# A two-layer graph network on one core: the exponentials beside the weighted rows are written by ScalarE instead of GpSimd

### What is the reference?

```python
ex = jnp.exp(alpha - amax[dst])
denom = jax.ops.segment_sum(ex, dst, num_segments=n)
alpha = ex / (denom[dst] + EPS)
msg = (v[src] + e) * alpha[..., None]
out = jax.ops.segment_sum(msg, dst, num_segments=n)
out = out.reshape(n, H * C)          # H = 4 heads of C = 64
return out + x @ Ws + bs
```

### Which lines change?

The copy of a tile's exponentials leaves `weigh` on GpSimd and stands, as an activation with the function Copy, at the head of `carry` on ScalarE. ScalarE waits for its own copy before it overwrites row 0, and for its own exponential before the pass. Besides, three semaphores of an unrelated early step (`r_ends`, `r_cin`, `r_rows`) become one that counts to three, `r_bank`; only the first of its places is shown.

```diff
-        r_step, r_ends, r_cin, r_rows = sem("r_step"), sem("r_ends"), sem("r_cin"), sem("r_rows")
+        r_step, r_bank = sem("r_step"), sem("r_bank")
...
+        w_copied = sem("w_copied")
...
                     w = ex[:, t * H:(t + 1) * H]
-                    nc.gpsimd.tensor_copy(e_rhs[:, b, D:CW], w)
                     nc.gpsimd.tensor_tensor(e_rhs[:, b, 0:D].rearrange("p (h c) -> p h c", h=H),
...
                 nc.scalar.activation(ex[:, :], ex[:, :], ACT.Exp, scale=float(C) ** -0.5).then_inc(exp_done, 1)
 
+                act.wait_ge(exp_done, l + 1)
+
                 def carry(t):
                     if not 0 <= t < TILES:
                         return
                     u = l * TILES + t
+                    reused(act, c_tot, u, EB)
+                    nc.scalar.activation(e_rhs[:, t % EB, D:CW], ex[:, t * H:(t + 1) * H], ACT.Copy).then_inc(w_copied, 1)
+                    act.wait_ge(w_copied, u + 1)
                     act.wait_ge(weighed, u + 1)
                     if t:
                         act.wait_ge(c_tot, u)
```

More of the change, by code:

```diff
@@ L962, in last_slots @@
                 elif n == 1:
-                    dve.wait_ge(r_ends, 1)
+                    dve.wait_ge(r_bank, 1)
                     step = chain(dve, r_step, 3, 4)
@@ L969, in last_slots @@
                 elif n == 2:
-                    dve.wait_ge(r_cin, 1)
+                    dve.wait_ge(r_bank, 2)
                     nc.vector.tensor_copy(m_cin[:, :], T_BANK[0][0:TILES, 0:64]).then_inc(r_step, 1)
@@ L975, in last_slots @@
                 else:
-                    dve.wait_ge(r_rows, 1)
+                    dve.wait_ge(r_bank, 3)
                     nc.vector.tensor_scalar(dst_at[:, :], T_BANK[0][:, 0:TILES], float(SLOTS), None, ALU.add).then_inc(rows_known, 1)
@@ L1288, in last_slots @@
                 if n == 0:
-                    nc.tensor.transpose(T_BANK[0][:, 0:TILES], m_end[:, :], ident[0:TILES, 0:TILES]).then_inc(r_ends, 1)
+                    nc.tensor.transpose(T_BANK[0][:, 0:TILES], m_end[:, :], ident[0:TILES, 0:TILES]).then_inc(r_bank, 1)
                 elif n == 1:
-                    nc.tensor.matmul(T_BANK[0][0:TILES, 0:64], m_in[:, :], ident[0:64, 0:64], start=True, stop=True).then_inc(r_cin, 1)
+                    nc.tensor.matmul(T_BANK[0][0:TILES, 0:64], m_in[:, :], ident[0:64, 0:64], start=True, stop=True).then_inc(r_bank, 1)
                 else:
-                    nc.tensor.transpose(T_BANK[0][:, 0:TILES], r_last, ident[0:TILES, 0:TILES]).then_inc(r_rows, 1)
+                    nc.tensor.transpose(T_BANK[0][:, 0:TILES], r_last, ident[0:TILES, 0:TILES]).then_inc(r_bank, 1)
             for i in range(EDGE_STEPS):
```

### What did one profiled run look like?

The page is one execution under the profiler, slowest core; times in us unless marked ns, Lnnn a source line. Parts: engine busy times, 40 slices in busy tenths (PEclk is TensorE's granted clock), DMA queues, the critical chain, the costliest instruction groups (busy, mean ns, idle before and its releaser), DMA issues. The chain is left out here.

```text
span 2427.4 us, 46360 instructions
## 1 busy us (share of the span) xinstructions
PE 2130.9 (88%) x12226; PEld 1717.2 (71%) x12226; DVE 1938.7 (80%) x6669; ACT 1398.5 (58%) x3397; POOL 1432.2 (59%) x1510
## 2 busy tenths in 40 slices
PE   4999998999999998899999997667799999985553
PEld 4888887888888887788888786444477777762221
DVE  7999998999999998777777777788556665668997
ACT  4776776777777777566666564444333333324443
POOL 7888876887544443666666661434444444426886
PEclk9999999999999999899999999777799999995555
DMA  7665664665655544455555553688555555546674
GB/s 198 178 189 173 197 191 136 190 184 182 192 190 188 184 156 141 147 172 169 174 176 172 158 176 120 215 248 254 170 166 167 167 166 166 166 137 178 204 204 121
DMA packets 303029, 428.59 MB, mean 177 GB/s; under 512 B 47428, under 2 KB 204240, under 8 KB 302768
## 3 DMA queue, kind: packets, MB, share of 16 engines
q1 hardware_dynamic: 262768, 335.62, 44.2%
q0 software_dynamic: 40000, 90.00, 13.3%
HBM read 244.82 MB, written 182.53 MB: 176 GB/s over the span
## 5 line engine op out<-in xcount | busy, mean ns | idle before, releaser
L641 ACT ACTIVATE d_x<-d_x,d_rs 128x256 f32<-128x256 f32 x784 | 407.8, 600 | 93.6 <-DVE d_rs L845 93.6
L1347 PE MATMUL bank<-w_qs,e_inT 128*128 128x512 f32 (+1 forms) x1800 | 435.6, 383 | 0.0
L456 POOL TENSOR_TENSOR d_x<-d_x,b_all 128x1024 f32<-128x1024 f32 x98 | 241.2, 2461 | 201.0 <-DMA d_x<-in_x 199.9
L1410 PE MATMUL bank<-e_rhs,e_eq 128*128 128x260 f32 x400 | 205.9, 611 | 169.6 <-DVE e_z L1157 112.2
L1347 PE MATMUL bank<-w_kv,e_inT 128*128 128x512 f32 x1200 | 347.8, 425 | 0.0
L1212 PE MATMUL bank<-d_x1T,w_qs 128*128 128x512 f32 x1176 | 347.2, 441 | 0.0
L1233 PE MATMUL bank<-w_qs,d_hT 128*128 128x256 f32 x2352 | 346.4, 298 | 0.0
L1347 PEld LDWEIGHTS bank<-w_qs,e_inT 128*128 128x128 f32 x1800 | 308.3, 191 | 41.2
L1233 PEld LDWEIGHTS bank<-w_qs,d_hT 128*128 128x128 f32 x2352 | 311.2, 194 | 2.9 <-issue 0.8
L743 ACT ACTIVATE e_sv<-bank 128x256 f32<-128x256 f32 x200 | 77.2, 386 | 395.6 <-PE bank L1347 395.6
L1014 DVE TENSOR_TENSOR e_inT<-bank,e_inT 128x512 fp32r<-128x512 f32 x200 | 137.8, 689 | 209.2 <-ACT e_inT L707 205.0
(11 more groups left out here) (171 smaller groups left out, 4833.8 us busy)
## 6 DMA issues: line engine op xcount, KB each, us to landing
self_val<-e_sv SPq DMA_DIRECT2D x200, 256.0 KB, 2.6
c_in<-self_val SPq DMA_DIRECT2D x200, 256.0 KB, 3.7
d_x<-in_x SPq DMA_DIRECT2D x98, 512.0 KB
out<-d_x SPq DMA_DIRECT2D x97, 512.0 KB, 3.3
e_row<-in_dst_rows SPq DMA_DIRECT2D x300, 64.0 KB, 4.4
e_attr<-in_attr SPq DMA_DIRECT2D x100, 128.0 KB
z_table<-c_in SPq DMA_DIRECT2D x100, 128.0 KB, 4.6
z_table<-e_z SPq DMA_DIRECT2D x100, 128.0 KB
```

Of the source, the lines that this page charges most:

```text
L456: nc.gpsimd.tensor_tensor(v, v, b0_all[:, None, :].to_broadcast([P, J, D]), ALU.add).then_inc(x_biased, 1)
L641: last = nc.scalar.activation(v, v, ACT.Identity, bias=d_rs[:, 1, which, j:j + 1], scale=d_rs[:, 0, which, j:j + 1])
L1347: last = nc.tensor.matmul(out_, cols(e_inT[:, t % 2, d, :], first + kk), w[:, p, kk, col:col + width], start=False, stop=(d, p, kk) == (HI ...
L1410: nc.tensor.matmul(TOT_BANK[t % TB][:, 0:CW], e_eq[:, t % EB, :], e_rhs[:, t % EB, :], start=True, stop=True).then_inc(c_tot, 1)
```

### What were the times without the change?

| | |
|---|---|
| time, median of 3 runs (lowest to highest) | 2422.66 us (2422.13 to 2424.37) |
| the profiled execution: own time, span | 2429.17 us, 2427.4 us |
| busy in that span: TensorE, VectorE, GpSimd, ScalarE | 2130.9, 1938.7, 1432.2, 1398.5 us |
| exponential copies of GpSimd, first and last start | 1515.9 us, 2400.0 us |

### What happened to the run time?

About level: a run takes 0.39% more time than it did.

| | before | after |
|---|---|---|
| time, median of 20 runs (lowest to highest) | 2422.34 us (2417.68 to 2428.69) | 2432.01 us (2420.86 to 2440.03) |
| ratio, 95% interval | | 1.0039 (1.0030 to 1.0049) |
| profiled execution: own time, span | 2429.17 us, 2427.4 us | 2430.43 us, 2428.6 us |
| mean of the granted clock over runs | 0.9199 (35 runs, beside the first experiments) | 0.9162 (20 runs) |

What follows compares the result with a forecast made beforehand. VectorE was taken to be nearly full in the second pass, and the carry-matmul-carry loop to pace the first pass's quiet stretches. A 1.0 us cost less 0.4 us saved gave +0.6 us: 2423 us, range 2417 to 2429.

Steps and rivals of the forecast that it cites:

- little is saved on GpSimd's side: Both passes: taking 200 copies, 38 us of busy time, off GpSimd is almost nowhere on the path.
- At the start of a pass: First tile of each pass waits for GpSimd, so the copy's 0.19 us is saved: 0.4 us for both passes.
- the copy fits into it, at no cost: Second pass: ScalarE's copy, put at 0.28 us, fits its 1.1 us wait for the matmul before each carry; cost zero.
- the 11 `carry` instructions: First pass: carries late from dense work pushed back up to 0.28 us each, 3.1 us at most, 1.0 us reaching the end.
- The rival named in the prediction: First pass: all 30 carries the matmul waited for delayed 0.28 us, 8.4 us, 2431 us; slower by over 0.2% had 0.13.

Runs made afterwards that it cites:

- the first experiments: Four kernels: early semaphores merged alone; copy moved in first pass only; in second only; the change with GpSimd's copy added back. Before beside them: median 2422.89 us.

### Why was the prediction wrong?

The prediction was 2423 us, within 0.2% of before, with 2417 to 2429 as the range. The change took 2432.01 us against 2422.34, ratio 1.0039 (1.0030 to 1.0049): slower by over 0.2%, which had been given a chance of 0.13.

**The main cause.** The copy was put at the head of ScalarE's `carry`, with a wait for it that `carry` takes on. The `carry` is a link of the loop from matmul to matmul in the first pass. With the same copies on ScalarE issued behind `carry`, one tile ahead, the time was 2423.29 us against 2420.46 beside it, ratio 1.0003 (0.9988 to 1.0018). So the change pays for the place of the copy and of the wait for it; ScalarE's added work and GpSimd's missing copy account for 0.18% at most (a copy by GpSimd added back to the change left it at 2431.67 us, ratio 1.0042). Alone, a third semaphore for `carry`, with no copy moved, cost 0.12% (0.03 to 0.21), and a ScalarE copy ahead of `carry` without a wait cost 0.24% (0.09 to 0.39).

**Right: little is saved on GpSimd's side.** The prediction held that `carry` hardly ever waits for the weighed rows, and so that 38 us of GpSimd's busy time buy next to nothing. GpSimd's busy time fell by 34.0 us, from 1432.2 to 1398.2, and the time did not fall. At the start of a pass, where 0.19 us was to be saved, the first `carry` of the first pass began 1.32 us behind the exponential's start, against 1.39 before: 0.07 us.

**Wrong: "the copy fits into it, at no cost" in the second pass.** The step set the copy's length against ScalarE's idle 1.1 us per tile. It did fit: ScalarE still waited 106.0 us for the matmul, against 112.7. But the pass, 225.0 to 225.6 us long in the kernels that left it as it was, took 227.5, and VectorE, which is full in it, got slower at an instruction that the change does not touch: the equality instruction, which makes the matrix that a tile's matmul uses. The pass's length goes with the sum of that instruction's times in all ten profiles:

| second pass, us | equality, us | kernel |
|---|---|---|
| 224.1 | 29.0 | copy behind `carry` |
| 225.0, 225.0 | 30.3, 30.3 | change in the first pass only; two spare copies in the first pass only |
| 225.1, 225.2, 225.6 | 30.1, 30.4, 31.0 | before; spare ScalarE copy without a wait; early semaphores merged |
| 226.0, 226.1 | 31.2, 31.2 | third semaphore alone; the change with GpSimd's copy added back |
| 227.2, 227.5 | 32.0, 32.5 | change in the second pass only; the change |

The prediction read an idle gap as free room, and did not ask what a different beat of ScalarE and GpSimd does to the engine that is full. That the equality instruction grows when it meets work of GpSimd is seen in single places; that this is all of the 2 us is read from the table, not shown by a run.

**Wrong in size: the first pass.** The prediction let the 11 `carry` instructions for which ScalarE is late from dense work be pushed back by up to 0.28 us each, 3.1 us at most, and a third of that reach the end, 1.0 us. The mechanism was right, and so was the count. Call a `carry` late where it starts over 0.05 us later behind the matmul's semaphore than the median one: there were 11 in the profile of before and 11 in that of the change. That of tile 7, right behind two dense activations, starts 0.97 us after the first of them before and 1.21 us after, as the copy and the wait for it now lie between; the steps behind it take 1.25 and 1.27 us (start us, us, engine, line; first before, then after):

```profile
1534.88 1.08 ACT L660 ACTIVATE d_x1T<-bank 128x512 fp32r<-128x512 f32 x2 [0.53 <-PE bank L1196]
1535.85 0.36 ACT L767 ACTIVATE e_rhs<-bank 1x260 f32<-1x260 f32 x1
...
1537.08 0.38 ACT L767 ACTIVATE e_rhs<-bank 1x260 f32<-1x260 f32 x1 [0.57 <-PE bank L1410]
...
1538.33 0.38 ACT L767 ACTIVATE e_rhs<-bank 1x260 f32<-1x260 f32 x1 [0.57 <-PE bank L1410]
```

```profile
1534.90 1.08 ACT L660 ACTIVATE d_x1T<-bank 128x512 fp32r<-128x512 f32 x2 [0.44 <-PE bank L1201]
1535.87 0.21 ACT L766 ACTIVATE e_rhs<-ex 128x4 f32<-128x4 f32 x1
1536.11 0.38 ACT L772 ACTIVATE e_rhs<-bank 1x260 f32<-1x260 f32 x1
...
1537.38 0.38 ACT L772 ACTIVATE e_rhs<-bank 1x260 f32<-1x260 f32 x1 [0.49 <-PE bank L1415]
...
1538.65 0.38 ACT L772 ACTIVATE e_rhs<-bank 1x260 f32<-1x260 f32 x1 [0.49 <-PE bank L1415]
```

The size was not. The lateness of these 11 adds up to 8.1 us before and 13.0 us in the change, 4.9 us more where 3.1 was the most allowed, mostly because three of them (tiles 3, 21 and 39) grew by 0.75 to 2.1 us each. In the other profiles it is 8.6 and 8.7 us where the first pass was left as it was, 9.6 with the copy behind `carry`, 9.8 with the third semaphore alone and with a spare copy on ScalarE that nobody reads or waits for, 12.4 with two of these, and 12.7 with the change in the first pass only and with GpSimd's copy added back. The pass itself took 205.2 us, against 203.3 in the profile of before and 200.0 in the kernel with only the early semaphores merged; it took 202.2 to 206.6 us in the five kernels with a ScalarE copy ahead of `carry` in it, and 198.9 to 203.3 in the five others. Two terms were missing in the sum.

- The wait that comes with the copy. It made three semaphores of `carry`'s two; the wait instruction took 38 ns instead of 17, and a quiet step of the pass 1.27 us instead of 1.25. That is 0.02 us in each step where the loop sets the pace, by estimate 1 to 1.5 us over some 65 of the 100 steps. In the kernel with a third semaphore alone it also shifted one equality instruction against GpSimd's 2.35 us addition, from 0.11 us ahead of it to 0.04, and that one took 2.47 us instead of 0.26. In the change the same happened (2.46 us), and the `carry` of the next tile was 1.8 us behind. This need not last to the end: with the third semaphore alone the whole pass took 198.9 us.
- The clock that goes with the delay. TensorE has two clock levels here, 1.2 and 2.4 GHz; a quiet step took 1.25 us at the high one and 1.78 at the low one. Over all runs the granted clock averaged 0.915 to 0.918 in the five kernels with a ScalarE copy ahead of `carry` in the first pass (0.9162 in the change) and 0.919 to 0.920 in the five others (0.9199 before, 0.9196 with the copy behind `carry`). Among the runs of one kernel, a clock lower by 0.001 went with 1.24 us more time, so by estimate 4.6 of the 9.7 us go with the clock lower by 0.0037. The single profile does not show it: the first 195 us had 0.76 in the change, but 0.76 in before too. Two spare copies per tile in the first pass alone gave a mean clock of 0.9163 and 2428.34 us, ratio 1.0025 (1.0007 to 1.0043).

**The rival named in the prediction** was all of 30 `carry` waits growing by 0.28 us, 8.4 us, 2431 us. Its time is near the measured one by luck: its count was not what happened. The matmul waited for `carry` in 20 places, 18.5 us in all, where it had been 30 places and 24.6 us, and the late `carry` instructions were the 11 that the prediction had priced at 1.0 us.

**What stays open.** The first and second pass of the one profile of the change are longer by 5.2 and 1.9 us than those of the kernel with only the early semaphores merged, but by 1.9 and 2.4 than those of before; the medians differ by 9.7. The clock, and with it the order of events in the first pass, differs from run to run (runs of the change spread over 19 us, those of before over 11), and no run held the clock fixed. So the split of the copy's part between ScalarE's lateness and the lower clock is argued, not shown, and so is which of the two leads. No run had `carry` wait for the copy with two semaphores in all, so the wait for the copy's own end is not priced apart from the third semaphore: `carry` began 0.22 to 0.24 us after the start of a copy that it waits for, where both were late, and 0.10 us after one that nobody waits for.

### What carries over to other kernels?

When work is moved to an engine with idle time, try it behind the instruction that others wait for, not ahead of it, and count the waits that it hangs on that instruction: here the same 200 copies cost 0.39% ahead of `carry` and nothing that could be measured behind it. An idle gap of 1.1 us per tile says that 0.19 us fits; it does not say that the engine which is full will keep its beat. Where single executions spread by 10 to 20 us, compare the lengths of the stages that the change touches, and many runs, rather than two spans.

### What did the runs show of the hardware?

A wait instruction of ScalarE that holds one semaphore took 17 ns, and one that holds two took 38, the medians in the changed kernel, with the third semaphore alone and with GpSimd's copy added back alike.

VectorE's equality instruction, 128x128 from an integer tile, took 0.26 us where it began 0.11 us ahead of a GpSimd addition of 2.37 us (before). It took 2.46 us when it began 0.01 us ahead of one of 2.35 us (the change) and 2.47 us when it was 0.04 us ahead (the third semaphore alone); with the copy behind `carry`, 0.04 us ahead was enough for 0.26 us. So the starts in the trace do not tell which of the two is held up when they lie this close. The Trainium skill, "SBUF — State Buffer", Who interferes with whom, has it that VectorE in its two-port modes and GpSimd shut each other out for a whole instruction, and that the one that issues first gets through. The 2.46 us, which end 0.10 us after GpSimd's addition, agree with the first; that the instruction which started first by the trace was the one held up does not bear out the second, and no run shows in which mode it ran.

The granted clock of TensorE in the first pass fell and rose between its two levels, and executions of the same work part there: in the profiles of before and of the kernel with only the early semaphores merged, the `carry` of tile 12 came 27.64 us into the pass in both, and that of tile 64 came 4.2 us apart.
